# Weighted sums of two steps in one block of TensorE, and the tasks laid out by pairs of steps

**Trace summary.** How to read it: one execution, slowest core, us unless ns; L and a number is a source line. 1 busy time by engine, 2 the same in 40 slices (tenths; PEclk the granted TensorE clock), 3 DMA queues, 4 the chain that set the end, 5 groups by cost and what they waited for, 6 DMA issues and landing times.

```text
span 801.3 us, 12395 instructions
## 1 busy us (share of the span) xinstructions
PE 784.0 (98%) x4260; PEld 538.7 (67%) x4260; DVE 519.2 (65%) x929; ACT 442.9 (55%) x853; POOL 385.7 (48%) x298
## 2 busy tenths in 40 slices
PE   7999999999999999999999999999999999999997
PEld 4655555655655655655655654579888898988987
DVE  6798878778778778778778775673433425343242
ACT  3267677577677677677677686742413224242331
POOL 3574664764764764764764741463341422334111
PEclk9899999999999999999999999999999999999999
DMA  5702423323323223223223234001010101101010
GB/s 188 195 5 90 102 68 115 78 68 116 76 68 119 73 68 118 74 68 94 71 68 97 69 89 166 19 16 40 2 34 0 33 0 33 33 0 33 0 33 27
DMA packets 44976, 52.99 MB, mean 66 GB/s; under 512 B 14328, under 2 KB 26424, under 8 KB 44928
## 3 DMA queue, kind: packets, MB, share of 16 engines
q1 hardware_dynamic: 43648, 51.75, 21.8%
q10 hardware_dynamic: 1280, 0.62, 0.3%
HBM read 16.39 MB, written 4.47 MB: 26 GB/s over the span
## 4 chain that ended last, share of the span: by engine, by line
PE 90%; DVE 5%; DMA 2%; POOL 1%; ACT 1%; SPq 1%; issue 0%; POOLq 0%; DVEq 0%; ACTq 0%
PE ps L509 29%; PE ps L626 17%; PE ps L535 15%; PE ps L618 14%; PE ps L690 11%; DVE maxima L979 2%; PE ps L515 2%; DMA w_raw<-w2t 1%; DVE rope_s L1002 1%; DVE trig L1001 1%; DVE kv L1008 1%; DMA stack<-parts 0%; PE ps L554 0%; PE ps L575 0%; DMA x<-x_in 0%
## 5 line engine op out<-in xcount | busy, mean ns | idle before, releaser
L979 DVE TENSOR_REDUCE maxima<-ps 128x1 f32<-128x512 f32 x512 | 319.7, 681 | 73.1 <-PE ps L618 72.7
L767 ACT ACTIVATE probs<-ps 128x512 f32<-128x512 f32 x512 | 271.9, 607 | 110.6 <-PE ps L626 110.5
L626 PE MATMUL ps<-stack 97*128 97x512 f32 x512 | 215.0, 424 | 1.1 <-ACT probs L767 1.1
L618 PE MATMUL ps<-stack 96*128 96x512 f32 x512 | 207.8, 406 | 3.9 <-DVE maxima L979 2.2
L626 PEld LDWEIGHTS ps<-stack 97*128 97x128 f32 x512 | 96.2, 189 | 127.4 <-ACT probs L767 75.0
L535 PE MATMUL ps<-probs,v_ones 128*32 128x512 f32 x1024 | 136.4, 605 | 0.0
L825 ACT ACTIVATE silu_sb<-ps 128x512 f32<-128x512 f32 x64 | 38.3, 598 | 161.9 <-PE ps L509 161.9
L1116 POOL CAST stack<-rope_rows 48x4096 fp32r<-48x4096 f32 (+1 forms) x32 | 113.3, 3552 | 18.2 <-DMA rope_rows<-r_hi 18.0
L618 PEld LDWEIGHTS ps<-stack 96*128 96x128 f32 x512 | 97.8, 191 | 29.7 <-DVE maxima L979 11.3
L1038 DVE TENSOR_TENSOR hid<-ps,silu_sb 128x512 f32<-128x512 f32 x64 | 44.2, 690 | 97.2 <-PE ps L509 90.2
L509 PE MATMUL ps<-h_hi,w_hi 128*128 128x512 f32 x256 | 80.9, 397 | 0.0
(11 more groups left out here) (122 smaller groups left out, 982.6 us busy)
## 6 DMA issues: line engine op xcount, KB each, us to landing
stack<-parts SPq DMA_DIRECT2D x190, 128.0 KB, 2.7
x<-x_in SPq DMA_DIRECT2D x8, 512.0 KB, 4.0
attn<-pv_sb SPq DMA_DIRECT2D x32, 128.0 KB
inv<-inv_dram SPq DMA_DIRECT2D x16, 256.0 KB
out<-x SPq DMA_DIRECT2D x7, 512.0 KB, 3.1
gate_now<-gates_dram SPq DMA_DIRECT2D x16, 128.0 KB, 3.7
wmod_sb<-wmod SPq DMA_DIRECT2D x1, 1024.0 KB, 8.1
w_raw<-w2t SPq DMA_DIRECT2D x1, 1024.0 KB, 5.8
```

The source lines that it names most:

```text
L618: nc.tensor.matmul(ps[:, MAXB + max_turn[at], :], stack[mg][0:MROW, 0, j, qt * P:(qt + 1) * P], stack[mg][0:MROW, 1, j, :], start=True, st ...
L626: nc.tensor.matmul(ps[:, SCB + sc_turn[at], :], stack[g][0:MROW + 1, 1, j, kt * P:(kt + 1) * P], stack[g][0:MROW + 1, 0, j, :], start=True ...
L767: nc.scalar.activation(probs[:, s % 2, j, :], ps[:, SCB + sc_turn[J * s + j], :], ACT.Exp, scale=SCALE).then_inc(exp_done, 1)
L979: nc.vector.tensor_reduce(out=maxima[mg % 2][:, TT * j + qt:TT * j + qt + 1], in_=ps[:, MAXB + max_turn[at], :], axis=AX.X, op=ALU.max).th ...
```

**Starting point.**

- time, median of three runs: 803.62 us (803.61 to 805.72)
- the profiled execution, its own time: 803.13 us
- its span in the trace: 801.3 us, granted clock 0.995
- TensorE busy: 784.0 us (98%)
- VectorE, ScalarE, GpSimd busy: 519.2, 442.9, 385.7 us
- weighted sums, L535, first start to last start: 47.7 to 516.1 us, 1024 records of 605 ns
- attention part, feed-forward part: to about 500 us, from about 500 us
- chain that ended last: TensorE 90%, VectorE 5%, DMA 2%

**Task.**

```python
mod = (_silu(L0_c) @ L0_wmod).reshape(8, 6, 1, -1)
sa, ca, ga, sb, cb, gb = (mod[:, i] for i in range(6))
ga = (2 * (ga >= 0) - 1) * jnp.maximum(jnp.abs(ga), 0.25)   # gb alike
h = _layernorm(x) * (1 + ca) + sa
# attention of h
kv_latent = h @ w_kv_down
k_c, v_c = kv_latent @ w_kv_up_k, kv_latent @ w_kv_up_v
k = concat([k_c, apply_rope(h @ w_k_rope)])
q = concat([h @ w_q_down @ w_q_up, apply_rope(h @ w_q_rope)])
attn = softmax(einsum('bqhd,bkhd->bhqk', q, k) * scale)
x = x + ga * (einsum('bhqk,bkhd->bqhd', attn, v_c) @ w_out)
# feed-forward
h = _layernorm(x) * (1 + cb) + sb
x = x + gb * (fwht(silu(h @ W1.T) * (h @ W3.T)) @ W2.T)
```

**Change tried.**

`prob_v` of two steps is now called in one place, in the middle of every even step, for the two steps before it. The exponentials have a third buffer, so that they run on. The list of tasks is split into three (first sequence, the steady ones, the last), with a place in the step for each: at its head, in its block or at its end. The transposes of h (`hT0`, `hT1`) move from steps 0 and 1 to steps 12 and 15 of the sequence before, for the sequence two later. VectorE reads kvrope in three pieces (steps 3 and 4), takes the statistics of the layer norm two by two at steps 0, 6 and 8, and the gates of the second body at steps 10 to 13. `y_gated` has a tensor of its own instead of lying in `h_raw`.

```diff
+        probs_c = sb("probs_c", [P, J, S])
-        y_gated = h_raw[:, :, :].rearrange("p a (t d) -> p (a t) d", d=D)
+        y_gated = sb("y_gated", [P, TT, D])[:, :, :]
+        probs_of = lambda n, s: (probs_ab[:, 0, :, :], probs_ab[:, 1, :, :], probs_c[:, :, :])[(STEPS * n + s) % 3]
...
-        TASKS = [
-            (0, "hT0", "ln"), (1, "hT1", "ln"), (2, "maxT1", "cur"), (3, "kvrope", "nxt"),
-            (4, "q0", "nxt"), (5, "k0", "nxt"), (6, "maxT2", "cur"), (7, "v0", "nxt"), (7, "fw0", "ffn"),
-            (8, "q1", "nxt"), (8, "fw1", "ffn"), (9, "k1", "nxt"), (9, "fw2", "ffn"), (10, "maxT3", "cur"),
-            (11, "out0", "prev"), (12, "out1", "prev"), (13, "v1", "nxt"), (13, "fw3", "ffn"),
-            (14, "maxT0", "nxt"),
...
+        STEADY = [
+            (1, AT_BLOCK, "q0", "nxt"), (2, AT_BLOCK, "maxT1", "cur"), (3, AT_BLOCK, "kvrope", "nxt"),
+            (5, AT_BLOCK, "k0", "nxt"), (6, AT_BLOCK, "maxT2", "cur"), (7, AT_BLOCK, "q1", "nxt"),
+            (8, AT_BLOCK, "k1", "nxt"), (9, AT_BLOCK, "v0", "nxt"), (10, AT_BLOCK, "maxT3", "cur"),
+            (11, AT_BLOCK, "out0", "prev"), (12, AT_BLOCK, "hT0", "ln"), (13, AT_BLOCK, "out1", "prev"),
+            (14, AT_BLOCK, "maxT0", "nxt"), (15, AT_HEAD, "v1", "nxt"), (15, AT_BLOCK, "hT1", "ln"),
+        ]
...
-        NORMALISE_AT = [(7, 0), (7, 2), (8, 0), (8, 2), (11, 0)]
+        NORMALISE_AT = {(0, 2): (0, 1), (6, 2): (2, 3), (8, 2): (TT,)}
...
                         if (j, tile) == (2, score_tile):
-                            for name in k.at(s):
+                            for name in k.at(s, AT_BLOCK):
                                 task(k, name)
-                            if s > 0 and k.cur:
+                            if s > 0 and s % 2 == 0 and k.cur:
+                                prob_v(k.b, s - 2)
                                 prob_v(k.b, s - 1)
                             if s == 0 and k.prev:
+                                prob_v(k.b - 1, STEPS - 2)
                                 prob_v(k.b - 1, STEPS - 1)
...
-                    wait(act, pv_done, STEPS * k.b + s - 1)
+                    wait(act, pv_done, STEPS * k.b + s - 2)
...
+                        if k.nxt and k.cur and s == 4 and j in (0, 2):
+                            read_kvrope(k, 1 if j == 0 else 2)
...
-    nc = bacc.Bacc("TRN2", target_bir_lowering=False, num_devices=1)
+    nc = bacc.Bacc("TRN2", target_bir_lowering=False, num_devices=1, dynamic_dma_scratch_size=2048)
```

More of the change, by code:

```diff
@@ L111, in adaln_block @@
         hada = wkr_raw[:, 0:P]
-        y_gated = h_raw[:, :, :].rearrange("p a (t d) -> p (a t) d", d=D)
+        y_gated = sb("y_gated", [P, TT, D])[:, :, :]
         y_last = attn[:, :, :].rearrange("p a (t d) -> p (a t) d", d=D)
-        gate_in, gate_row, gate_sign = inv[0:B, 0, :], inv[0:B, 1, :], attn[0:B, 0, :]
+        gate_in, gate_sign = (y_gated[0:B, 2 * i:2 * i + 2, :].rearrange("p t d -> p (t d)") for i in range(2))
         def layer(*tensors):
@@ L189, in adaln_block @@
         ROPE_PARTS = ((r_hi, r_hi), (r_hi, r_lo), (r_lo, r_hi))
-        TASKS = [
[5 rows of a table removed]
-        ]
-        FIRST, SECOND = ("ln", "nxt"), ("cur", "ln", "nxt")
-        MIDDLE, LAST = ("prev", "cur", "ln", "nxt"), ("prev", "cur", "ln", "ffn")
+        AT_HEAD, AT_BLOCK, AT_END = 0, 2, 4
+        FIRST, SECOND = ("open", "nxt", "ln"), ("cur", "nxt", "ln")
+        MIDDLE, LAST = ("prev", "cur", "nxt", "ln"), ("prev", "cur", "ffn")
+        OPENING = [
+            (0, AT_BLOCK, "in0", "open"), (1, AT_BLOCK, "in1", "open"), (3, AT_BLOCK, "kvrope", "nxt"),
+            (4, AT_BLOCK, "q0", "nxt"), (5, AT_BLOCK, "k0", "nxt"), (7, AT_BLOCK, "v0", "nxt"), (8, AT_BLOCK, "q1", "nxt"),
+            (9, AT_BLOCK, "k1", "nxt"), (13, AT_BLOCK, "v1", "nxt"), (14, AT_BLOCK, "maxT0", "nxt"),
+            (15, AT_END, "hT0", "ln"), (15, AT_END, "hT1", "ln"),
+        ]
@@ L200, in adaln_block, with tasks_of @@
+        CLOSING = [
+            (2, AT_BLOCK, "maxT1", "cur"), (6, AT_BLOCK, "maxT2", "cur"), (7, AT_BLOCK, "fw0", "ffn"),
+            (8, AT_BLOCK, "fw1", "ffn"), (9, AT_BLOCK, "fw2", "ffn"), (10, AT_BLOCK, "maxT3", "cur"),
+            (11, AT_BLOCK, "out0", "prev"), (12, AT_BLOCK, "out1", "prev"), (13, AT_BLOCK, "fw3", "ffn"),
+        ]
+        def tasks_of(kinds):
+            return [t for t in {FIRST: OPENING, LAST: CLOSING}.get(kinds, STEADY) if t[3] in kinds]
         FIRST_BANKS = {
-            "hT0": (SCB, []), "hT1": (SCB + 1, []), "kvrope": (SCB + 2, []), "q0": (MISC, [(mod_sb, 2)]),
+            "in0": (SCB, []), "in1": (SCB + 1, []), "kvrope": (SCB + 2, []), "q0": (MISC, [(mod_sb, 2)]),
@@ L211, in __init__, with at @@
                 self.prev, self.cur, self.nxt, self.ffn = (k in kinds for k in ("prev", "cur", "nxt", "ffn"))
+                self.ln = "ln" in kinds
                 self.normalised = normalised or (b + 2, 0)
-                self.tasks = [t for t in TASKS if t[2] in kinds]
+                self.tasks = tasks_of(kinds)
             def bank(self, name):
                 return FIRST_BANKS[name][0] if self.kinds == FIRST else MISC
-            def at(self, step):
-                return [t[1] for t in self.tasks if t[0] == step]
+            def at(self, step, place):
+                return [t[2] for t in self.tasks if t[0:2] == (step, place)]
             def used(self, name):
-                uses = lambda kinds: sum(t[2] in kinds for t in TASKS)
-                here = [t[1] for t in self.tasks].index(name)
+                uses = lambda kinds: len(tasks_of(kinds))
+                here = [t[2] for t in self.tasks].index(name)
                 if self.kinds == FIRST:
@@ L244, in task_before @@
         def task_before(k, name):
-            sequence = {"prev": k.b - 1, "cur": k.b, "nxt": k.b + 1, "ln": k.b + 1, "ffn": 0}
-            here = [(t[1], sequence[t[2]]) for t in k.tasks]
+            sequence = {"prev": k.b - 1, "cur": k.b, "nxt": k.b + 1, "ln": k.b + 2, "open": 0, "ffn": 0}
+            here = [(t[2], sequence[t[3]]) for t in k.tasks]
             at = [t[0] for t in here].index(name)
@@ L253, in task_before @@
             kinds = {SECOND: FIRST, MIDDLE: SECOND, LAST: MIDDLE}[k.kinds]
-            before = [t for t in TASKS if t[2] in kinds][-1]
-            return before[1], sequence[before[2]] - 1
+            before = tasks_of(kinds)[-1]
+            return before[2], k.b + 1 if before[3] == "ln" else sequence[before[3]] - 1
         def on(engine, body):
@@ L431, in body @@
                     part_pv(k.b, 2)
+                if k.kinds == SECOND:
+                    sp.wait_ge(gate_sb, 1)
+                    sp.dma_start(gates_dram, gate_in).then_inc(gates_sent, 16)
+                    sp.wait_ge(gates_sent, 16)
                 if k.kinds == FIRST:
@@ L536, in prob_v @@
                                             v_ones[:, pt, J * pg + j, :, :].rearrange("p d o -> p (d o)"),
-                                            probs[:, s % 2, j, :], start=pt == 0, stop=pt == TT - 1)
+                                            probs_of(b, s)[:, j, :], start=pt == 0, stop=pt == TT - 1)
                 last.then_inc(pv_done, 1)
@@ L631, in body @@
                                     (2, score_tile), (3, max_tile), (3, score_tile)):
+                        if (j, tile) == (0, max_tile):
+                            for name in k.at(s, AT_HEAD):
+                                task(k, name)
                         if (j, tile) == (2, score_tile):
-                            for name in k.at(s):
+                            for name in k.at(s, AT_BLOCK):
                                 task(k, name)
-                            if s > 0 and k.cur:
+                            if s > 0 and s % 2 == 0 and k.cur:
+                                prob_v(k.b, s - 2)
                                 prob_v(k.b, s - 1)
                             if s == 0 and k.prev:
+                                prob_v(k.b - 1, STEPS - 2)
                                 prob_v(k.b - 1, STEPS - 1)
@@ L644, in body @@
                             nc.tensor.matmul(ps[:, bank, :], wkr_hi[:, 0, :], h_hi[:, 0, :], start=True, stop=True)
+                    for name in k.at(s, AT_END):
+                        task(k, name)
             on(pe, body)
@@ L748, in body @@
                                 copy_pv(k.b, s // TT - 1)
-                        if s in (1, 2) and j == 0 and k.kinds != FIRST:
-                            h_hi_part(k.b + 1, s - 1)
+                        if (s, j) == (0, 0) and k.kinds != FIRST:
+                            h_hi_part(k.b + 1, 1)
+                        if (s, j) == (13, 0) and k.ln and k.kinds != FIRST:
+                            h_hi_part(k.b + 2, 0)
                         if (s, j) == (3, 0) and k.prev:
@@ L756, in body @@
                             attn_hi_part(k.b, 0)
[L757 to L759 removed]
+                        for name in k.at(s, j):
```

(80 more changed lines are left out.)

58 lines of the change are left out of this document (22 added, 36 removed).

**After the run.** Change in run time: +0.77%.

The changed kernel took 810.25 us (median; 808.7 to 812.51), against 804.55 us for the kernel before. The ratio is 1.0077, with a 95% interval of 1.0052 to 1.0101: slower, where 791.5 us was predicted.

A forecast was written before the change was run, and what follows sets the result against it. TensorE was taken to bound the attention part. From 803.6 us, 18 us saved by joined blocks and 6 us of new waits gave 791.6 us; predicted 791.5 us, range 785 to 800.

The forecast's parts named there:

- What set the pace: Attention part: TensorE sets the pace, busy 69.66 of 70 us, against VectorE 56.00 and ScalarE 49.15.
- The saving: Weighted sums, two blocks back to back: 0.28 us less a pair, 64 pairs, 18 us at most.
- What comes back: Attention part, TensorE's tiles between double blocks: new waits for VectorE's maxima, 0.8 us a sequence, 6 us in all.
- one tight pair (steps 4 and 5): Attention part, steps 4 and 5: the pair without margin, VectorE about 7.0 us of work against 6.4.
- The opening moves by under 1 us: Opening of the kernel, ahead of the steady part: its time changes by under 1 us.
- The way to a slower end: Steps without sums: TensorE starved at maxima and score banks, 0.45 us a pair, about 814 us; slower given 0.06.

**Why the prediction was wrong.**

**What set the pace: right.** The prediction had TensorE set it in the attention part, busy 69.66 of 70 us, with 1.18 us for a block of weighted sums. In the steady part of the kernel before that holds: with row maxima over 384 of 512 keys and exponentials of 384 of 512 queries, a sequence still took 59.70 us in place of 59.83.

**The saving: right, and too small.** It was put at 0.28 us for each pair of steps, 18 us in all. Summed over one sequence (from its first score tile to that of the next), TensorE's intervals for the sums, the first tiles behind them and the tasks beside them came to 2.81 us less, 0.35 us a pair. The Trainium skill, "TensorEngine Tiling (Array Packing)", says under "Key Properties" that a change of tiling mode drains the engine. The trace agrees: the first tile behind a block took 0.34 us and a tile in a run 0.235, and a joined block has one such switch less in each direction.

**What comes back: the step that failed.** It compared totals of a pair of steps, 7.0 us of TensorE with 5.9 us of VectorE, took the difference for a margin, found one tight pair (steps 4 and 5), and put the new waits at 0.8 us a sequence, 6 us in all. Measured was 2.99 us a sequence more in score and maximum tiles that come late, 0.37 us a pair, which is more than the saving. The margin of the totals sits in the wrong place. It lies under the sums, and in the kernel before a block of sums stood right behind the products of every step; the odd steps have none now. In a pair of steady steps of the changed kernel, VectorE, ScalarE and TensorE:

```profile
250.34 0.69 DVE L1069 TENSOR_TENSOR parts<-ps,parts 128x512 fp32r<-128x512 f32 x1
250.94 2.47 DVE L1019 TENSOR_REDUCE maxima<-ps 128x1 f32<-128x512 f32 x4
253.34 0.74 DVE L893 BATCH_NORM_STATS2 stats<-x 128x6 f32<-128x256 f32 x2
254.85 1.29 DVE L1019 TENSOR_REDUCE maxima<-ps 128x1 f32<-128x512 f32 x2 [0.78 <-PE ps L644]
```
```profile
252.49 0.26 ACT L845 ACTIVATE neg_max<-ps 16x128 fp32r<-16x128 f32 x1
252.78 0.52 ACTq L847 DMA_DIRECT2D stack<-neg_max  x1
254.61 1.57 ACT L806 ACTIVATE probs_ab<-ps 128x512 f32<-128x512 f32 x3 [1.86 <-PE ps L652]
```
```profile
250.79 0.49 PE L652 MATMUL ps<-stack 97*128 97x512 f32 x1
251.68 0.50 PE L644 MATMUL ps<-stack 96*128 96x512 f32 x1 [0.40 <-DVE maxima L1019]
252.02 0.27 PE L598 MATMUL ps<-first,maxima 128*16 128x128 f32 x1
252.22 1.07 PE L560 MATMUL ps<-probs_ab,v_ones 128*32 128x512 f32 x8
253.11 1.04 PE L560 MATMUL ps<-probs_c,v_ones 128*32 128x512 f32 x8
254.08 0.50 PE L652 MATMUL ps<-stack 97*128 97x512 f32 x1
```

Behind the product k0, whose low part (what rounding it to float32r leaves) VectorE makes for 0.69 us at 250.34, TensorE goes straight on with tiles, and the fourth maximum tile comes 0.65 us late (251.68 - 250.79 - 0.235). The double block then stands from 252.22 to 254.08. VectorE reads the last full banks until 253.41 and makes statistics until 254.08, then has nothing to read for 0.78 us; ScalarE has nothing to read for 1.86 us, from 252.75 to 254.61, most of it inside the block. With three banks each, neither can work ahead there for the run of tiles that follows. Three such products (q0, k0, q1, in steps 1, 5 and 7) make 2.2 of the 3.55 us of late tiles of a sequence; the prediction had seen one of the three. With the sums put back into every step, all else kept, none of these three tiles was late, and the late tiles took 1.04 us.

The sum also had only one reader in it: ScalarE was left out. With maxima over 384 keys alone a sequence went from 60.02 to 59.45 us, with exponentials of 384 queries alone to 59.38, with both to 58.63. The two cuts about add up, so each reader holds tiles of its own.

**"The opening moves by under 1 us": wrong.** The second body, the first with scores of its own sequence, went from 57.60 to 64.82 us. The prediction gave no reason for this term. The product of the gates landed beside a copy of GpSimd (3.86 us instead of 0.67), and ScalarE's reads of the transposes landed ahead of its table load, which had run in idle time; TensorE stood for 1.04 and 2.52 us, and the granted clock halved for 6.8 and 3.4 us behind them.

**The main cause of the measured 6 us.** It is the opening: with the gates back at steps 0 to 3 and the table loaded early, and nothing else changed, the kernel took 805.7 us in place of 810.25, against 804.31 us for the kernel before, measured beside it, with no low clock left in the second body. How much each of the two pieces is worth in time is less sure: the gates alone gave 1.6 us (808.66 us), within the scatter. That the time then is not 12 us below the kernel before, as predicted, is the late tiles: 2.8 us a sequence saved, 3.0 us given back. The joining of blocks itself is not the loss: taken apart again, with all else kept, the kernel took 814.05 us.

The way to a slower end that the prediction named, tiles starved at the banks of maxima and scores by 0.45 us a pair, was close to what the steady part did (0.37 us a pair), and was held for the unlikely case. Its 814 us lie near the measured 810 by luck: it had the loss come from the tiles, which only cancelled the saving, and the loss came from the opening.

What stays open: the 1.4 us between the kernel before and the one with gates and table load early (from the eighth sequence's first score tile to the end, the profiled executions of the changed kernels differ from it by 1.1 to 1.5 us), and the 0.4 us of late tiles behind no such product once both readers are short.

**What to carry to other kernels.**

When work of one engine is bunched, compare the readers' work with the time outside the bunch, for every reader, and grant them inside the bunch no more than the banks hold; totals of a period hide this. Ask too what the bunched work had stood behind: here the sums had given VectorE the time for its part of a product. Work that is moved gets new neighbours: ask which engine it can collide with there, and what in that queue (a table load, a copy) had been hidden in idle time before. Price a pause of TensorE with the clock behind it: here pauses of 1.0 and 2.5 us had 6.8 and 3.4 us at half clock behind them, up to another 3.4 and 1.7 us by my estimate.

**What the runs showed of the hardware.**

A small VectorE instruction with two SBUF inputs (the third gate operation, 8 x 512) took 3.86 us beside a GpSimd copy of 3.59 us, 1.31 us in the kernel before, beside the last 0.8 us of such a copy, and 0.67 us with nothing of GpSimd beside it (with the gates put back to steps 0 to 3). In nine of the ten profiled executions it started while an instruction of GpSimd was running, and in each of the nine it ended 0.54 to 0.55 us after the end of a GpSimd instruction. In eight that was the one running at its start, a copy of 3.59 to 3.80 us (in the change it ended at 93.66 us and the gate operation at 94.20) or a product of 0.73 to 1.28 us; in one it was the instruction behind the copy. So it waited for whole instructions, whatever they worked on. The first gate operation has one SBUF input, took 0.40 us at best and waited alike: 2.52 us and 3.40 us beside such copies in the kernel before with maxima over 384 keys and with both readers shortened, each time ending 0.28 us after the copy. VectorE's row maxima, read from PSUM, were not held: none of the 512 of the change took over 0.70 us. That the two engines meet at an interface that they share is inferred from this timing, not tried apart.

A pause of TensorE was not always followed by the low clock. In the second body, behind a pause of 2.5 us the granted clock fell to 0.50 for 3.4 us, behind one of 1.04 us for 6.8 us, behind one of 1.90 us (blocks taken apart) and one of 1.46 us (the kernel before with maxima over 384 keys) for 3.4 us; behind one of 0.89 us (maxima over 384 keys) and one of 1.12 us (gates and table load early) it stayed at 1.00.

The granted clock is part of the scatter, and not all of it. The four executions of the change took 812.51, 810.86, 809.65 and 808.7 us at mean clocks of 0.989, 0.992, 0.993 and 0.996, in that order. In the kernel before the order does not hold: executions at 0.998 took 805.5 to 806.3 us, those at 0.994 took 802.6 to 804.2.
